# A recommender tower: hot indices by DMA in place of TensorE, eight tables in SBUF in place of nine

## The edit

- **Indices by DMA.** `spread_indices`, `s_ps`, the float16 copies of indices and identity are gone. SP loads each pair of index rows (2 x 256 int32) to all 128 partitions, 256 KB, into `hot_idx` in SBUF, two pairs being held (`load_indices`). There are 32 such loads, the third and later waiting for one-hots.
- **Row numbers in PSUM.** The comparison's other operand is copied once to PSUM (`rows_ps`).
- **Eight tables.** Table 25 is gathered instead: 18 gathers per tile in place of 17, 288 in all; `keep_pace` has other numbers.
- **Dense features transposed.** They are laid out transposed on the host and loaded once per unit (`dT`); they are not turned by PE. ACT places them in `xT` (`place_dense`). The number of transposes per tile stays at 18.
- **Unit 0 partly looked up whole.** Its look-ups 0 to 5 use the uncut table: 8 float32 matmuls. `hot_low` of a table is made later, from a float32r copy that ACT puts in the gram's banks (`bank_part`, `cut_tables`), so the first gram waits for all of these. PE's and ACT's order for unit 0 stands in functions `first_unit` of their own, with two look-ups of unit 1 at the end.
- **The end.** `last_layers` has another order.

```diff
-HOT = (2, 3, 6, 8, 9, 22, 23, 24, 25)
+HOT = (2, 3, 6, 8, 9, 22, 23, 24)
...
+    WHOLE = 6
+
+    SPLITS = (0, 6, 1) + tuple(range(7, NH)) + (2, 3, 4, 5)
...
+            def load_indices(i):
+
+                if i >= 2:
+
+                    sp.wait_ge(onehot_ready, 2 * i - 2)
+                pair = hot_ids[2 * i:2 * i + 2, :].rearrange("a s -> (a s)").unsqueeze(0).to_broadcast([P, 2 * UNIT])
+                sp.dma_start(hot_idx[:, i % 2].rearrange("p a s -> p (a s)"), pair).then_inc(hot_idx_landed[i % 2], 16)
...
+            def load_dense(u):
+                if u:
+
+                    sp.wait_ge(dense_placed, u)
+                    sp.wait_ge(dense_cut, u)
+                sp.dma_start(dT[:], dense_t[u]).then_inc(dense_landed, 16)
...
+            load_indices(0)
+            load_table(0)
+            load_indices(1)
+            for h in range(1, NH):
+                load_table(h)
+            load_dense(0)
             sp.dma_start(small_s[:], small).then_inc(small_landed, 16)
-            for t in range(2, TILES):
-
-                sp.wait_ge(turned, NUMBER["cold", t - 2, 0] + 1)
-                load_dense(t)
-                if t == 2:
+            for i in range(2, ROW_PAIRS):
+                u, h = divmod(2 * i, NH)
+                load_indices(i)
+                if i == 5:
                     load_weights()
+                if u and h in (2, 3):
+                    load_dense(u)
...
                 if u == 0:
-                    if m >= 7:
-                        pool.wait_ge(looked_up, (m - 7) // 3 + 1)
+                    if m >= 10:
+                        pool.wait_ge(looked_up, min((m - 10) // 3 + 1, NH - 1))
...
-                        pool.wait_ge(looked_up, NH * u + k - 2 * CHUNKS + 1)
+                        pool.wait_ge(looked_up, NH * u + min(k - 2 * CHUNKS + 1, NH))
...
+                if u == 0 and h < WHOLE:
+                    pe.wait_ge(table_landed[h], 16)
+                    pe.wait_ge(onehot_ready, h + 1)
                     for k in range(HOT_ROWS):
...
+                        last = pe.matmul(out, stage[:, h, P * k:P * (k + 1)], picks[:, k, :].bitcast(F32),
+                                         start=(k == 0), stop=(k == HOT_ROWS - 1))
...
                 if c == 0:
 
+                    pe.wait_ge(dense_placed, t // 2 + 1)
                     pe.wait_ge(hot_out, PAIRS * (t // 2 + 1))
                     pe.wait_ge(emptied, NUMBER["cold", t, RUNS - 1] + 1)
                     if t == 0:
                         pe.wait_ge(pads_zero, 1)
+
+                        pe.wait_ge(table_cut, NH)
...
-                last_second_part(0)
+                layer(UNITS - 2, M1 + M2)
                 last_first_part(2)
-                last_second_part(1)
                 last_first_part(3)
-                last_second_part(2)
-                layer(UNITS - 2, M1 + M2)
-                last_second_part(3)
+                for k in range(M1):
+                    last_second_part(k)
...
-                here = s_ps[0:P, h % 2, :].unsqueeze(1).to_broadcast([P, HOT_ROWS, UNIT])
-                rows = row_of[:].unsqueeze(2).to_broadcast([P, HOT_ROWS, UNIT])
+                here = hot_idx[:, n // 2 % 2, n % 2, :].unsqueeze(1).to_broadcast([P, HOT_ROWS, UNIT])
+                rows = rows_ps[:, 0:HOT_ROWS].unsqueeze(2).to_broadcast([P, HOT_ROWS, UNIT])
...
+            def cut_tables(start, end):
+
+                for n in range(start, end):
+                    h = SPLITS[n]
+                    dve.wait_ge(table_banked, n + 1)
+                    if h < WHOLE:
+
+                        dve.wait_ge(looked_up, h + 1)
+                    dve.tensor_tensor(hot_low[:, h, :], stage[:, h, :], g_ps[n % 2][:].rearrange("p g c -> p (g c)"),
+                                      ALU.subtract).then_inc(table_cut, 1)
...
+            def bank_part(n):
+
+                if n >= 2:
+
+                    act.wait_ge(table_cut, n - 1)
+                act.copy(g_ps[n % 2][:].rearrange("p g c -> p (g c)").bitcast(F32R),
+                         stage[:, SPLITS[n], :]).then_inc(table_banked, 1)
...
+            def place_dense(u):
+                act.wait_ge(dense_landed, 16 * (u + 1))
+                if u:
+
+                    act.wait_ge(gram_done, CHUNKS * 2 * u)
+                act.copy(xT[:, :, :, 0].rearrange("d a (n j) -> d a j n", j=GROUP),
+                         dT[:].rearrange("d (a j n) -> d a j n", a=2, j=GROUP)).then_inc(dense_placed, 1)
```

More of the change, by code:

```diff
@@ L47, in pair_rows, with dlrm_tower @@
     return out
-def dlrm_tower(nc, dense, ids, hot_ids, hot_tables, tables, w_pairs, w_dense, w_dense2, w2, small, y):
-    B, D = dense.shape
+def dlrm_tower(nc, dense_t, cold_ids, hot_ids, hot_tables, tables, w_pairs, w_dense, w_dense2, w2, small, y):
+    UNITS, D, UNIT = dense_t.shape
     H1, H2 = w2.shape
-    TILES = B // P
-    UNITS = TILES // 2
-    UNIT = 2 * P
+    TILES = 2 * UNITS
+    B = P * TILES
     NH, NC = len(HOT), len(COLD)
@@ L184, in dlrm_tower @@
         z_cut = sem("z_cut")
+        dense_placed = sem("dense_placed")
         dense_high = sem("dense_high")
@@ L317, in begin @@
                 return t_ps
-            def spread_indices(u, c):
-                n = PAIRS * u + c
-                if n == 0:
-                    pe.wait_ge(hot_idx_ready, 1)
-                    pe.wait_ge(pick_ready, 1)
-                else:
-                    pe.wait_ge(onehot_ready, NH * u + 2 * c)
-                for a in range(min(2, NH - 2 * c)):
-                    row = NH * u + 2 * c + a
-                    last = pe.matmul(s_ps[:, a, :], ident16[0:UNITS * NH, row:row + 1].to_broadcast([UNITS * NH, P]),
-                                     hot_idx[:], start=True, stop=True)
-                last.then_inc(spread, 1)
             def look_up(u, h):
@@ L350, in turn @@
                 bank = begin(("cold", t, r))
-                if r == 0:
-                    pe.wait_ge(dense_landed[t % 2], 16 * (t // 2 + 1))
-                pe.wait_ge(gathered[t % 2][r], 16 * (len(COLD_RUNS[r]) - (r == 0)) * (t // 2 + 1))
-                for n, place in enumerate(COLD_RUNS[r]):
-                    last = pe.transpose(bank[:, n, :], emb[:, t % 2, place, :], ident[:])
+                pe.wait_ge(gathered[t % 2][r], 16 * len(COLD_RUNS[r]) * (t // 2 + 1))
+                for i, n in enumerate(COLD_RUNS[r]):
+                    last = pe.transpose(bank[:, i, :], emb[:, t % 2, n, :], ident[:])
                 last.then_inc(turned, 1)
@@ L794, in _ @@
                     weight_part(7)
-                if u:
-                    layer(u - 1, 1)
-                copy_hot(u, 4)
+                layer(u - 1, 1)
+                for c in range(4, PAIRS):
+                    copy_hot(u, c)
                 copy_cold(odd, 0)
-                if u:
-                    layer(u - 1, 2)
+                layer(u - 1, 2)
                 copy_gram(even, 0)
@@ L804, in _ @@
                 copy_cold(odd, 2)
-                if u:
-                    layer(u - 1, 3)
+                layer(u - 1, 3)
                 copy_cold(odd, 3)
@@ L819, in _ @@
             layer(UNITS - 2, M1 + 1)
-            for i in range(M1):
-                layer(UNITS - 1, i)
+            layer(UNITS - 1, 0)
+            layer(UNITS - 1, 1)
             layer(UNITS - 2, M1 + M2)
-            for i in range(M1, LAYERS):
+            for i in range(2, LAYERS):
                 layer(UNITS - 1, i)
@@ L839 @@
     B = ids.shape[0]
-    D = laid["r_dense_features"].shape[1]
+    dense = laid.pop("r_dense_features")
+    D = dense.shape[1]
+    laid["dense_t"] = dense.reshape(P // 4, 4, B // (2 * P), 2, D).transpose(2, 4, 3, 1, 0).reshape(-1, D, 2 * P)
+    laid["cold_ids"] = laid.pop("ids")[:, list(COLD)]
     laid["hot_ids"] = ids.reshape(P, B // P, -1)[:, :, list(HOT)].transpose(1, 2, 0).reshape(
```

310 lines of the change are left out of this document (168 added, 142 removed).

## The computation

```
e = stack([tbl_f[ids[:, f]] for f in range(26)], axis=1)      # 2048 x 26 x 128
combined = concatenate([dense[:, None, :], e], axis=1)        # 2048 x 27 x 128
interactions = einsum('bfd,bgd->bfg', combined, combined)
flat = interactions[:, iu0, iu1]                              # 351 pairs, i < j
h = concatenate([dense, flat, dense], axis=1)                 # 607 columns
h = relu(h @ W_top1 + b_top1)                                 # 512
h = relu(h @ W_top2 + b_top2)                                 # 256
y = h @ W_top3                                                # 2048 x 1
```

## Where the time went without the edit

| | |
|---|---|
| median of 3 runs | 410.75 us (409.88 to 411.14) |
| profiled execution: its time | 410.52 us |
| its span, first to last instruction | 408.8 us |
| mean granted clock of PE | 0.988 of full |
| busy | PE 377.5, DVE 279.3, ACT 181.8, POOL 263.6 us |
| gathers on POOL | 272 |
| moved by DMA | 26.21 MB, 64 GB/s |

### One profiled run, no edit

The page is one execution under the profiler, slowest core; times in us unless marked ns, Lnnn a source line. Parts: engine busy times, 40 slices in busy tenths (PEclk is TensorE's granted clock), DMA queues, the critical chain, the costliest instruction groups (busy, mean ns, idle before and its releaser), DMA issues.

```text
span 408.8 us, 7927 instructions
## 1 busy us (share of the span) xinstructions
PE 377.5 (92%) x3224; PEld 370.2 (91%) x3224; DVE 279.3 (68%) x279; ACT 181.8 (44%) x410; POOL 263.6 (64%) x281
## 2 busy tenths in 40 slices
PE   1687589999999999999999999999999999999996
PEld 0686489999999999999999999999999999999986
DVE  6987837969677677658577677678568586772451
ACT  3442335455533555245633364335633465325643
POOL 6477777777777667775677557766677647774000
PEclk9999969999999999999999999999999999999998
DMA  7816222222222212221122212212122212211000
GB/s 231 334 42 204 74 54 65 51 55 60 54 58 53 51 47 59 53 54 45 47 60 56 55 35 63 52 47 54 45 59 53 55 36 53 57 51 37 2 2 1
DMA packets 14112, 26.21 MB, mean 64 GB/s; under 512 B 5192, under 2 KB 7952, under 8 KB 14076
## 3 DMA queue, kind: packets, MB, share of 16 engines
q0 software_dynamic: 8704, 17.84, 17.0%
q1 hardware_dynamic: 5276, 7.86, 5.9%
q10 hardware_dynamic: 96, 0.00, 0.0%
HBM read 25.68 MB, written 0.01 MB: 63 GB/s over the span
## 4 chain that ended last, share of the span: by engine, by line
PE 80%; DVE 9%; POOL 4%; DMA 3%; issue 3%; ACT 1%; SPq 0%; DVEq 0%; ACTq 0%; POOLq 0%
PE l_ps L343 30%; PE g_ps L373 24%; DVE onehot L541 8%; PE t_ps L355 6%; POOL emb L303 4%; PE h_ps L385 4%; PE h_ps L386 4%; PE h_ps L387 4%; DMA emb<-in_tbl,idx 2%; PE s_ps L330 2%; PE h_ps L432 2%; PE t_ps L381 1%; DMA hot_raw<-in_hot_ids 1%; DVE zf L565 0%; PE g_ps L387 0%
## 5 line engine op out<-in xcount | busy, mean ns | idle before, releaser
L303 POOL DMA_INDIRECT emb<-in_tbl,idx x272 | 261.4, 961 | 109.8 <-issue 73.1
L541 DVE TENSOR_TENSOR onehot<-s_ps,row_of 128x2048 fp32r<-128x2048 f32 x72 | 163.5, 2288 | 39.6 <-PE s_ps L330 38.8
L373 PE MATMUL g_ps<-xT 128*123 128x108 f32 x1024 | 118.1, 273 | 0.0
L373 PEld LDWEIGHTS g_ps<-xT 128*123 128x123 f32 x1024 | 115.6, 190 | 0.1
L343 PE MATMUL l_ps<-onehot,hot_low 128*128 128x256 f32 x576 | 85.5, 291 | 6.0 <-issue 3.6
L343 PE MATMUL l_ps<-onehot,hot_high 128*128 128x256 f32 x576 | 81.3, 284 | 0.0
L343 PEld LDWEIGHTS l_ps<-onehot,hot_low 128*128 128x128 f32 x576 | 74.1, 192 | 7.7 <-issue 4.0
L709 ACT COPY zg<-g_ps 27x216 f32<-27x216 f32 x160 | 52.6, 329 | 53.1 <-PE g_ps L373 52.0
L343 PEld LDWEIGHTS l_ps<-onehot,hot_high 128*128 128x128 f32 x576 | 74.9, 194 | 0.0
L688 ACT COPY xT<-l_ps 128x512 f32<-128x512 f32 (+1 forms) x40 | 24.8, 621 | 86.1 <-PE l_ps L343 86.1
L698 ACT COPY xT<-t_ps 128x512 f32<-128x512 f32 (+1 forms) x80 | 47.5, 594 | 25.6 <-PE t_ps L355 24.6
(11 more groups left out here) (63 smaller groups left out, 284.1 us busy)
## 6 DMA issues: line engine op xcount, KB each, us to landing
stage<-in_hot_tables SPq DMA_DIRECT2D x9, 512.0 KB, 8.6
emb<-in_tbl,idx POOLq DMA_INDIRECT x272, 2.6
emb<-in_r_dense_features SPq DMA_DIRECT2D x16, 64.0 KB
wz<-in_W_pairs SPq DMA_DIRECT2D x1, 512.0 KB
w2s<-in_W_top SPq DMA_DIRECT2D x1, 512.0 KB, 7.2
wz<-in_W_dense SPq DMA_DIRECT2D x1, 256.0 KB
wd<-in_W_dense SPq DMA_DIRECT2D x1, 256.0 KB
wz<-in_W_pairs SPq DMA_DIRECT2D x1, 216.0 KB
```

The costliest lines, as they stand in the source:

```text
L303: pool.indirect_dma_start(emb[:, t % 2, place, :], None, tables[f][:, :], bass.IndirectOffsetOnAxis(ap=idx[:, t, f:f + 1], axis=0)).then_i ...
L373: last = pe.matmul(g_ps[c % 2][0:TALL, i, 0:WIDE], four.rearrange("d s f -> d (s f)")[:, 0:TALL], four[:, :, 0:FEATS], start=True, stop=True)
L541: dve.tensor_tensor(onehot[n % ONEHOTS][:], here, rows, ALU.is_equal).then_inc(onehot_ready, 1)
```

## Timing with the edit

Run time went down by 2.4%.

| | before | after | forecast |
|---|---|---|---|
| median | 410.6 us (4 runs) | 400.67 us (399.89 to 401.52, 4 runs) | 396.3 us (393.5 to 402.0) |
| profiled execution; its span | 410.52; 408.8 us | 401.52; 399.8 us | 394.4 us of span |
| last gather starts | | 370.02 us | 364.3 us |

The ratio to the runs of before is 0.976, 95% interval 0.973 to 0.9789. The change is faster, within the range: by 9.9 us where 14.5 were forecast, and the median lies 4.4 us above the forecast. The profiled execution is the slowest of the four, 0.85 us above the median, so that its span is 5.4 us above the one forecast. The question left is where these 5.4 us went.

What follows compares the result with a forecast made beforehand. PE filled the old kernel; POOL's issue of gathers would bound the new one. Last gather at 364.3 us, plus 2.7 landing and 27.4 to the end, gives 394.4 of span; plus 1.72 and 0.23, 396.3 us (393.5 to 402).

Steps and rivals of the forecast that it cites:

- The bound: Whole units: POOL's issue of 36 gathers at 1.249 us, 44.95 us a unit, exceeds PE's 43.8 and becomes the bound.
- The rival that gathers issue faster: Gathers without waits start less than 1.249 us apart, so PE sets the time, 387 us; chance 0.03.
- Its waits on PE must then have gone: POOL no longer waits for PE: 3.7 us left at a unit's 29th gather; unit 0's 11th reached at 16.5 us.
- the walk through unit 0: PE in unit 0: eight look-ups from 7.5 to about 36 us, idle to about 41, unit end at 62.
- What unit 0 gains is hidden: Units 0 and 1: PE could end unit 1 at 100 to 104 us, but POOL ends it at 104.6 or later.
- the first rival: PE, or a chain through ACT and DVE, keeps a period above POOL's, from 45.4 us a unit on; chance 0.20.
- Held gathers: DVE subtractions hold gathers: 0.8 us for the weights' plus 1.0 us, taken between 0 and 2.8, for the small ones.
- PE's period: PE alone in a whole unit: 46.78 - 1.91 - 1.79 + 0.7 = 43.8 us.
- The new wait: PE ahead of layer part 2, until ACT empties the bank of part 1: 0.7 us a unit.
- Index loads: 32 loads of 256 KB on SP cost nothing; a unit's last pair must land within 6.4 us.
- The slower rival: The new one-hot holds POOL, about 1.6 us for each of 64, near 500 us; chance 0.04.
- The end: From the last turn to the end of the span: 27.4 us, reordered last layers closing gaps of 0.4.

Runs made afterwards that it cites:

- edit 1: Changed kernel without the `keep_pace` call, so gathers wait only for a free place in emb: 396.03 us, ratio 0.964.
- edit 2: Changed kernel with ACT's last four bank copies of unit 0 moved ahead of copies that wait for PE: 395.94 us, ratio 0.9632.
- edit 9: Changed kernel with tables' low parts cut against `hot_high` in SBUF, no bank copies on ACT, no wait for cuts before the first gram: 398.5 us.
- edit 3: Changed kernel with table 25's gather left out in tiles 4 to 15 (34 gathers a unit, some products not computed from the right data): 395.47 us.
- edit 4: Changed kernel with the earlier bank copies and table 25's gather left out in tiles 4 to 15, together: 388.94 us, ratio 0.9466.
- all three: Changed kernel without `keep_pace`, with the last four bank copies earlier and dense features at the last place of xT: 396.07 us, ratio 0.9649.

## Review

### Why the prediction was right, and where it was off

- **The bound.** Right: POOL's issue of gathers became the bound, at 1.249 us each. Where POOL waited for nothing the last gather was right to 0.1 us (364.32 and 364.41 for 364.3), but that closely by luck: gather 2 starts at 4.74 us and not at the 5.29 called unchanged, and gathers were held by 2.5 and 2.2 us for 1.8. The two cancel. The rival that gathers issue faster fell.
- **The step that failed:** "Its waits on PE must then have gone", with the walk through unit 0 that stood behind it. POOL waited 6.9 us, 4.3 of them in one place. I compared POOL with PE at two points, the 11th gather of unit 0 and the 29th of a whole unit, and not at the gathers of unit 1 that `keep_pace` ties to unit 0's grams; and my walk had PE there some 5 us too early. "What unit 0 gains is hidden" was the consequence: hidden it would have been, had POOL been full from the start. Edits 1 and 2 show it. That the time still fell inside the range is luck in part: the upper end, 402, stood there for the first rival, and the 5.7 us at the last gather were charged nowhere.
- **PE's walk through unit 0**, term by term. First look-up 7.5 us forecast, 8.68 measured, since the one-hot waited for its index load until 6.25 us. A whole look-up 3.5 us forecast and 3.6 measured, but the first two took 10.04 together, 2.8 us more. This length is not fixed: in the kernels of edits 1 and 9, which are the same up to there on PE, it was 8.62 and 8.70 us. Two waits for ACT's copies, 0.67 us at 19.82 and 1.1 at 36.3, were not in it. First gram 41 forecast, 45.81 measured. The lower clock behind it was counted on, and came: turn and gram took 1.06 and 3.61 us.
- **PE's period.** 43.8 forecast, 43.96 measured where POOL holds nothing up (edits 1, 3 and 4). The new wait was 0.5 us for 0.7.
- **Held gathers.** 1.0 us charged beside the weights' 0.8; measured 1.6 in all in the changed kernel, and 2.2, 2.5 and 2.7 where POOL runs without a gap (edits 2, 1 and all three), in edits 1 and 2 mostly because one of the weights' subtractions held a gather for 1.1 us where it held one for 0.4. Not reckoned with: a copy on DVE with one SBUF input (`zc<-zf`) holds a gather too, by 0.1 us (at 193.87 us in edit 1).
- **Index loads** at no cost in whole units: right. In unit 0 they cost the one-hots 4.6 us of waiting, which was not in the walk.
- **The first rival**, a chain of PE above 45.4 us a unit, did not come about: PE alone needs 43.96, and even with nine tables 44.92. (Its 45.4 starts from 103.6 us, where the sum has 104.6 for the end of unit 1; with that it is 45.3.) **The slower rival** was real as a mechanism: without the PSUM copy the kernel is 15.6% slower than before.
- **The end:** 27.1 us measured for 27.4.

**What stays open.** The first ten matmul records of the first look-ups took 4.0 us and the next 24 took 5.8, or 0.40 and 0.24 us each, at DMA shares of 1.02 and 1.03 and a granted clock that reads 1.00 in both:

```profile
8.68:12.70 4.02, 4.02 (x10) 3.21 (x11) 4.02 (x2) 2.88 (x3) 3.10 (x4) 1.00 1.02 394
12.70:18.50 5.80, 5.80 (x24) 4.97 (x23) 3.43 (x3) 1.04 (x1) 4.28 (x6) 1.00 1.03 379
```

The load on the DMA engines is the same in both, so it does not explain the difference; DVE and ACT were busier in the first stretch. PE had been idle for 8.68 us before. In the kernel before, too, the first half look-up took 2.05 us where a later one takes 1.12. Whether some work on PE ahead of it would help was not tried. Not tried either: a kernel that looks table 25 up in some units and gathers it in others. An estimate from the times above: POOL needs 45.1 us a unit with eight tables and 2.5 less with nine, PE 43.96 and 44.92. With nine tables in a third of the units both would need about 44.3, 0.8 less than 45.1, some 5 us in all, from which comes off what the ninth table costs to load, copy and cut.

### What to carry to other kernels

When a change moves work from the busiest engine to the second, work out both periods, with and without the exchange: here the longer one was PE's 44.92 us without it and POOL's 45.1 with it, so that it gave nothing in a whole unit. An engine that is to run without a gap must do so from its first instruction: list every wait that ties it to another engine, those of the start among them, and put the other engine's time beside each. Gains found one at a time do not add up when all of them lead to the same full chain (4.6, 4.7 and 0.8 us alone, 4.6 together).

### What was unexpected of the hardware

- ACT's copy of 128 x 512 from PSUM into `xT`, two neighbouring places at a time, takes 1.03 to 1.08 us where a pair lies across a multiple of 16 bytes (places 19 and 23), and 0.60 to 0.65 us where it does not.
- The first matmul records after the start take 0.40 us each where the next take 0.24, while the granted clock reads 1.00 for both.
- A one-hot with both inputs in SBUF is no slower itself (2.29 us), but 64 of them cost another engine 78.5 us.
